# Delta-rule attention with a looked-up feed-forward: a product of probabilities between the heads of an update, GpSimd's additions in halves, and three moves

### What is the reference?

```python
def step(carry, seg):                     # 8 segments of 64 tokens, batch 2, 16 heads of 128
    mem, z = carry
    qq, kk, vv = seg
    sigma_q = elu(qq) + 1.0
    scores = where(causal, einsum('bhsk,bhtk->bhst', qq, kk) / DK ** 0.5, -inf)
    att_dot = softmax(scores) @ vv
    att_mem = sigma_q @ mem / (sigma_q @ z)
    sigma_k = elu(kk) + 1.0
    delta = vv - sigma_k @ mem / (sigma_k @ z)
    mem_new = mem + einsum('bhsk,bhsv->bhkv', sigma_k, delta)
    z_new = z + sigma_k.sum(-2)
    att = beta * att_mem + (1.0 - beta) * att_dot
    return (mem_new, z_new), att.reshape(B, SEG, H * DV) @ Wo

xn = layernorm(x)                         # 2048 tokens of 256
s = scan(step, xn @ Wq, xn @ Wk, xn @ Wv) # x is cut to (2, 512) rows for each block of the scan
g = silu(ffn(xn))                         # gate, up, down: weights lut[idx], 688 wide, 16 entries
out = x + s * g
```

### What does the change do?

Inside `update`, the two heads of the second and of the third state update are issued apart, with one product of probabilities and values between them. GpSimd adds each tile of hits in two instructions of half the columns. The subtraction 1 - beta goes from the end of a pair's last block to the next pair's first, behind the first state addition. In the prologue GpSimd's three subtractions for the low parts of the weights wait until the first block is normalised. In the last step the transposes of the tables stand behind the transposes of the keys and are spread over the links that follow.

```diff
--- before.py
+++ after.py
@@ -375,7 +375,9 @@
 
                 pool.wait_ge(acc_done, n * (LUT + 1) + k + 1)
                 pool.wait_ge(hit_done, n * LUT + k + 1)
-                nc.gpsimd.tensor_tensor(w_acc[:, :], w_acc[:, :], hit[:, k % 2, :], ALU.add).then_inc(acc_done, 1)
+                for cols in (slice(0, LW // 2), slice(LW // 2, LW)):
+                    done = nc.gpsimd.tensor_tensor(w_acc[:, cols], w_acc[:, cols], hit[:, k % 2, cols], ALU.add)
+                done.then_inc(acc_done, 1)
 
             def first_values(w, par, first=False):
 
@@ -432,6 +434,7 @@
                         k += 1
                 assert k == LUT
 
+            pool.wait_ge(xn_done, TPB)
             for i in range(3):
                 split_lo(0, i)
 
@@ -606,15 +609,16 @@
                     if not front:
                         weights_out(fills)
 
-                other((0, 1))
                 skn(0)
                 skn(1)
+                other((0,))
                 fill(1)
                 softmax_exp(u, 1)
-                other((2,))
+                other((1,))
                 if first:
                     wo_round(0)
                 pt(0)
+                other((2,))
                 queries(1, 0)
                 queries(1, 1)
                 pt(1)
@@ -820,7 +824,7 @@
                                         gate_s[rows, j % 2, :].rearrange("p (g q e) -> p g q e", q=QB, e=RE), ALU.mult)\
                   .then_inc(h_done, 1)
 
-            def step(hp, t, last=False):
+            def step(hp, t, first=False, last=False):
                 u = hp * NB + t
                 par = t % 2
                 front = not (last and t == NB - 1)
@@ -887,11 +891,13 @@
                     if not front:
                         weights_rest(fills)
 
-                other((0, 1))
+                other((0,))
                 mem_add(0)
+                if t == 0 and not first:
+                    betas_ready(hp)
                 if front:
                     sigma(w, 1 - par, 1)
-                other((2,))
+                other((1, 2))
                 applied(1)
                 other((3,))
                 pv(0, 0)
@@ -924,8 +930,6 @@
                     if not front:
                         hidden(0, h)
                 other(range(NFT_GU, NFT))
-                if t == NB - 1 and not last:
-                    betas_ready(hp + 1)
 
             for t in range(1, NB):
 
@@ -943,7 +947,7 @@
             betas_ready(0)
             nc.vector.memset(spare[:, 6:7], 0.0).then_inc(h_done, 2)
             sigma(1, 1, 0)
-            step(0, 0)
+            step(0, 0, first=True)
             with dve.Fori(0, NHP - 1) as hp:
                 for t in range(1, NB):
                     step(hp, t)
@@ -1127,17 +1131,15 @@
                         pe.wait_ge(attT_out, 2 * u + 1)
                     else:
                         pe.wait_ge(prob_done, 2 * u + 1)
-                        if not front:
-                            pe.wait_ge(ft_out, 2)
                     pe.wait_ge(sig_done, 4 * u + h + 1)
                     for k in range(3):
                         cols = slice(k * P, (k + 1) * P)
                         done = nc.tensor.transpose((sx[0], tr[0])[h][:, cols], sig_k[:, h, cols], ident[:, :])
                     done.then_inc(skn_done, 1)
 
-                def update(seg):
-
-                    for h in range(HU):
+                def update(seg, heads=range(HU)):
+
+                    for h in heads:
                         if seg == 0:
                             pe.wait_ge(skn_out, 2 * u + h + 1)
                             pe.wait_ge(first_done, 2 * u + 2)
@@ -1213,23 +1215,25 @@
                     if not front:
                         turn_weights(fills)
 
-                other((0, 1))
                 skn(0)
                 skn(1)
                 fill(2)
+                other((0,))
+                update(0)
+                other((1,))
+                pt(0)
                 other((2,))
-                update(0)
-                pt(0)
-                other((3,))
                 apply(1)
                 pt(1)
                 pv(0, 0)
+                other((3,))
                 fill(3)
                 if not front:
                     first_gate(0)
                 other((4,))
-                update(1)
+                update(1, (0,))
                 pv(0, 1)
+                update(1, (1,))
                 apply(2)
                 fill(4)
                 other((5,))
@@ -1239,8 +1243,9 @@
                     wo_part(0)
                 else:
                     score(0)
-                update(2)
+                update(2, (0,))
                 pv(1, 0)
+                update(2, (1,))
                 wo_part(1)
                 pv(1, 1)
                 apply(3)
```

### What does the profiler show before the change?

One profiled execution on the slowest core, in us unless ns is written; L12 is line 12 of the kernel. 1 busy time (PEld: TensorE's weight loads), 2 busy tenths in 40 slices (PEclk: granted clock), 3 DMA queues, 4 the chain that ended last, 5 costly groups with the idle time before them and its releaser, 6 DMA issues.

```text
span 918.9 us, 19426 instructions
## 1 busy us (share of the span) xinstructions
PE 871.6 (95%) x6130; PEld 796.0 (87%) x6130; DVE 655.7 (71%) x1667; ACT 552.7 (60%) x1283; POOL 642.4 (70%) x463
## 2 busy tenths in 40 slices
PE   4989999999999999999999999999999999889997
PEld 2878989898989898889888988989898988789997
DVE  7788686878777877777787868686868686643323
ACT  4767665667566666766575747675667564633332
POOL 4598768767777778777978598769967799313223
PEclk9999999999999999999999999999999999999999
DMA  7400001000100010001000100001000000000112
GB/s 230 133 1 1 7 13 48 1 6 0 59 1 0 6 58 2 0 6 58 1 0 6 58 1 0 6 16 44 1 6 0 25 1 1 14 24 15 44 46 58
DMA packets 20762, 22.93 MB, mean 25 GB/s; under 512 B 1632, under 2 KB 18400, under 8 KB 20704
## 3 DMA queue, kind: packets, MB, share of 16 engines
q1 hardware_dynamic: 20704, 22.33, 7.6%
HBM read 15.76 MB, written 2.11 MB: 19 GB/s over the span
## 4 chain that ended last, share of the span: by engine, by line
PE 80%; DVE 10%; issue 6%; ACT 2%; DMA 1%; DVEq 0%; ACTq 0%
PE pj L983 9%; PE pj L985 9%; PE pj L984 9%; PE cb L1149 7%; PE sx L1030 6%; PE cb L1161 6%; PE sx L983 4%; PE sx L984 4%; PE sx L985 4%; PE tr L1207 3%; PE cb L1165 3%; PE tr L1189 3%; PE sx L1189 3%; DVE attT_lo L882 2%; PE tr L1176 2%
## 5 line engine op out<-in xcount | busy, mean ns | idle before, releaser
L373 POOL TENSOR_SCALAR hit<-idx_now,small 128x544 f32<-128x544 int32 x128 | 282.9, 2210 | 9.4
L378 POOL TENSOR_TENSOR w_acc<-w_acc,hit 128x544 f32<-128x544 f32 x128 | 180.3, 1408 | 13.5 <-POOL hit L373 0.5
L601 ACT ACTIVATE att_mem<-cb,small 64x128 f32<-64x128 f32 x256 | 92.9, 363 | 60.2 <-DVE delta L847 55.8
L983 PE MATMUL pj<-xT_hi,w_hi 128*128 128x512 f32 x256 | 113.7, 444 | 2.5 <-DVE xT_lo L753 1.8
L985 PE MATMUL pj<-xT_hi,w_lo 128*128 128x512 f32 x256 | 102.9, 402 | 0.0
L984 PE MATMUL pj<-xT_lo,w_hi 128*128 128x512 f32 x256 | 102.5, 400 | 0.0
L882 DVE TENSOR_TENSOR attT_lo<-tr,attT_hi 128x512 fp32r<-128x512 f32 x64 | 73.1, 1143 | 37.6 <-ACT attT_hi L469 37.6
L387 POOL TENSOR_TENSOR v_first<-v,beta 64x256 f32<-64x256 f32 x64 | 49.2, 769 | 70.4 <-ACT v L469 43.1
L847 DVE SCALAR_TENSOR_TENSOR delta<-cb,small,vb 64x128 f32<-64x128 f32 x256 | 89.8, 351 | 11.5
L536 ACT ACTIVATE prob<-sx,small 128x128 f32<-128x128 f32 x256 | 75.5, 411 | 36.2 <-DVE small L798 36.2
L462 POOL TENSOR_TENSOR hT_lo<-h_f,hT_hi 128x512 fp32r<-128x512 f32 x24 | 32.4, 1354 | 87.2 <-ACT hT_hi L469 87.2
(11 more groups left out here) (145 smaller groups left out, 2558.5 us busy)
## 6 DMA issues: line engine op xcount, KB each, us to landing
idx_now<-looked SPq DMA_DIRECT2D x8, 272.0 KB, 2.4
looked<-w_acc SPq DMA_DIRECT2D x8, 272.0 KB, 2.4
xn<-in_L_attn_x SPq DMA_DIRECT2D x4, 512.0 KB, 7.4
w_raw<-in_L_attn_Wk SPq DMA_DIRECT2D x8, 256.0 KB, 2.9
w_raw<-in_L_attn_Wq SPq DMA_DIRECT2D x8, 256.0 KB, 3.2
w_raw<-in_L_attn_Wv SPq DMA_DIRECT2D x8, 256.0 KB, 3.4
xn<-in_L_attn_Wo SPq DMA_DIRECT2D x1, 2048.0 KB, 9.2
x_in<-in_L_attn_x SPq DMA_DIRECT2D x16, 128.0 KB, 2.6
```

What stands on the lines that cost most here:

```text
L373: nc.gpsimd.tensor_scalar(hit[:, k % 2, :], idx_now[:, :], float(k), lut_bc[:, k:k + 1], ALU.is_equal, ALU.mult).then_inc(hit_done, 1)
L378: nc.gpsimd.tensor_tensor(w_acc[:, :], w_acc[:, :], hit[:, k % 2, :], ALU.add).then_inc(acc_done, 1)
L601: done = nc.scalar.activation(att_mem[rows, h, seg - 1, :], cb[h][rows, b * V1:b * V1 + DK], ACT.Copy, scale=r_den[rows, h, b:b + 1])
L983: mm(out_, a_hi, b_hi, start=first, stop=False)
```

### How fast was the old version?

| | before |
|---|---|
| median of three runs | 921.46 us (918.18 to 921.93) |
| the profiled execution: its time | 920.71 us |
| the profiled execution: its span | 918.9 us |
| TensorE busy, products | 871.6 us, 95% |
| TensorE busy, weight loads | 796.0 us, 87% |
| VectorE busy | 655.7 us, 71% |
| ScalarE busy | 552.7 us, 60% |
| GpSimd busy | 642.4 us, 70% |
| share of the chain that ended last: TensorE, VectorE | 80%, 10% |

### What was predicted before the run?

The prediction took TensorE, busy 95% of the span, to bound the kernel. Its terms summed as 4 + 2.5 + 2 + 1.5 = 10 us, from 921.5 to 911.5 us, between 903 and 919.

### Did it help?

Run time stayed within half a per cent, down by 0.42%.

| | before | after |
|---|---|---|
| median of 20 runs | 921.01 us (915.82 to 927.6) | 917.9 us (915.34 to 920.69) |
| ratio, 95% interval | | 0.9958 [0.9941, 0.9976] |
| the profiled execution: its time | 920.71 us | 915.34 us |
| the profiled execution: its span | 918.9 us | 913.6 us |
| start of the first projection | 13.65 us | 11.08 us |

The ratio puts the gain at 0.42%, the medians at 3.1 us; by these medians 9.5 us had been forecast. The steps are counted here by the key transposes that open each of them: in the trace after, those of the second step begin at 58.05 and those of the thirty-first at 758.68 us, before at 63.01 and 757.09 us. So both ends became shorter, and the 29 steps between became 6.5 us longer.

What follows compares the result with a forecast made beforehand.

Steps and rivals of the forecast that it cites:

- a term of 4 us of gain: Second and third state updates: a product between the heads fills TensorE's waits, 0.1 to 0.15 us for each of 32 updates.
- the two ends: Prologue and last update: 2 us won by holding back GpSimd's subtractions, 1.5 us by moving the table transposes.
- The reordered updates fill waits of TensorE: Repeated updates: a product of probabilities fills the second head's wait of about 0.6 us; 4 us won over 32 updates.
- The way to the other side: Repeated updates: second head's later addition makes each application wait 0.3 us longer, giving 922 us or more; slower had 0.08.
- GpSimd's additions in halves: VectorE's chain: sigma's waits for GpSimd adds at most about half as long; 0.08 us an update on TensorE's path, 2.5 us.
- 1-beta at another place: The subtraction 1-beta, moved between a pair's blocks: neutral, 0 us.
- The prologue and the last step: Start: subtractions no longer stretch normalisations, 2 us; last update: about half of TensorE's 3.61 us wait returns, 1.5 us.

### Why was the prediction wrong?

The change as a whole took 917.9 us against 921.0 before, 3.1 us less by the medians and 0.42% by the ratio; 911.5 us, 1.0% less, had been forecast. **The main cause is the third state update, issued head by head with a product between: it makes VectorE late for everything behind it. With both updates issued whole again the kernel went from 917.9 to 908.4 us.** With the third update alone divided the ratio to the kernel before was 0.9968, with the second alone 0.9914, with neither 0.9872, with both 0.9958. That 917.9 us lies inside the stated 903 to 919 us is luck: a term of 4 us of gain came out as a loss of 8 to 9.5 us, and the additions in halves and the two ends gave more than forecast.

- *The reordered updates fill waits of TensorE: 4 us won.* This step failed, in sign. It took TensorE's busy share of 95% and its waits before the updates (11.4 us in 18 waits) as time to be won, in every step. Those waits did go. But nearly all of them had stood before the second update: with the third alone divided 10.3 us in 18 places are back, with the second alone divided none. So dividing the third update had nearly none of them to fill. And each step carries a serial chain through VectorE, and VectorE takes its list in order: both state additions first, then sigma, divisions and outputs. A product put ahead of the second head's third update delayed the second addition by 0.39 us in the last step of a pair, VectorE stood idle there for 0.46 us, and the transposes of the outputs came 0.71 us later. Over the steps VectorE's wait before the additions grew from 36.9 to 55.4 us. For the second update the prediction had written that where the additions end last the wait only moves. The trace shows it: the second head's waiting weight load went, and the applications waited 10 us for the additions instead. In the 29 middle steps dividing the second alone cost 3.7 us, the third alone 11.0 us.
- *The way to the other side: the second head's addition comes later.* It was the right mechanism, named as a risk of 0.3 us a step on the applications. The larger part fell on the third update and on the outputs behind it, where a late VectorE also met GpSimd's products of values and beta.
- *GpSimd's additions in halves: 2.5 us won.* The mechanism was right, the size about a fifth of what was measured on the whole change: with whole additions it took 930.2 us, 12.3 us more. The estimate of 0.08 us a step took a wait to be halved now and then. Each step has four additions at places that repeat, and in the last step of a pair one of them met the sigma operations (VectorE's elu + 1) between the first state update and the divisions, on the chain: with whole additions 1.68 us for an operation that takes 0.55 us alone. Without the divided updates the halves and 1-beta together gave 6.6 us (914.97 to 908.42 us).
- *1-beta at another place: nothing.* With 1-beta alone at its old place the kernel took 919.2 us, 1.3 us more by the medians and about 3 us by the ratios (0.9993 and 0.9958), with intervals that meet end to end. No cost of the move shows; a small gain is possible.
- *The prologue and the last step: 2 and 1.5 us won.* A kernel with these two parts alone took 915.0 us against 920.6, so together they gave 5.6 us where 3.5 had been forecast. With the whole change the normalisations fell from 4.46 to 1.49 us and the first projection began 2.57 us earlier. But little of this reached the steps by itself: with the two parts alone the second step began 0.8 us earlier than before, at the same granted clock of 0.93 up to there. The last step was the part sized too low. TensorE's wait of 3.61 us before the key transposes became waits of 0.2 and 1.8 us, so about half came back, as forecast; yet from the thirty-first step to the end the trace with the two parts alone is 5.7 us shorter than before. The granted clock there was 0.96 before and 0.98 with the two parts alone. How much of the rest is the clock, and how much of the clock is the doing of the change, was not tested.

Put in a row, the medians give the sum: the two ends brought the kernel from 920.6 to 915.0 us, the halves and 1-beta from there to 908.4 us, and the divided updates took 9.5 us back, to 917.9 us.

Why a GpSimd addition holds a sigma operation at all: in the traces, the VectorE operations that read two tiles of SBUF stretch beside GpSimd's additions (0.55 to 1.68 us), and so did the normalisations beside its subtractions, while the divisions that read PSUM, with one tile from SBUF, kept their mean: 351 ns before, 350 after. The Trainium skill, "SBUF — State Buffer", section "Who interferes with whom", says that a VectorE instruction with two SBUF inputs contends with a GpSimd instruction that reads SBUF, and that where the pair of ports is contended for in a two-port mode the first to issue has it for its whole instruction. For the additions the trace agrees: the sigma operation that began 0.07 us after a whole addition ended 0.41 us after it.

### What carries over to other kernels?

A gap on the busiest engine is worth filling only if the next link of the serial chain does not pass through what is pushed back: look at which engine takes the two results in order, and what stands behind them in its list. A small delay there can meet another engine's work and grow. Where a GpSimd instruction holds VectorE, as the additions of two SBUF tiles did here, its length sets how long VectorE can be held, so shorter instructions can be worth more than the GpSimd time that they add. And two traces are compared only with the granted clock of each stretch beside them: here it was 0.96 and 1.00 for the last 162 and 155 us.

### What did the runs show of the hardware?

Halving GpSimd's additions raised its busy time from 636.8 to 653.5 us, between the change with whole additions and the change as it stands, and yet the latter is 12.3 us faster.

GpSimd's hits did not hold VectorE as its additions did. Two rows of the whole change show it, a hit, and two VectorE additions of SBUF tiles that began in the midst of it:

```profile
413.00 2.10 POOL L373 TENSOR_SCALAR hit<-idx_now,small 128x544 f32<-128x544 int32 x1
...
414.41 0.75 DVE L881 TENSOR_TENSOR att<-att,att_mem 128x256 f32<-128x256 f32 x2
```

The two additions took 0.75 us together and were done 0.06 us after the hit's end, so they had not waited for it; one that meets a whole GpSimd addition can take 1.58 us alone (the longest of this line before, with a median of 0.42 us). By the rule of the Trainium skill named above, the hit, which reads SBUF, would hold them too; for this form with one tile as input the measurement differs, and it decides.

And behind the divided third update 0.39 us of lateness became 0.70 us within two operations of VectorE, which met GpSimd's products.
